# Row groups for the spread products, a new order at the seam of layers 0 and 1, and head sums turned by transposes

**Trace summary.** One profiled execution on the slowest core, in us unless ns is written; L12 is line 12 of the kernel. 1 busy time (PEld: TensorE's weight loads), 2 busy tenths in 40 slices (PEclk: granted clock), 3 DMA queues, 4 the chain that ended last, 5 costly groups with the idle time before them and its releaser, 6 DMA issues.

```text
span 1983.8 us, 39740 instructions
## 1 busy us (share of the span) xinstructions
PE 1940.0 (98%) x14592; PEld 1512.2 (76%) x14592; DVE 1664.3 (84%) x3398; ACT 1516.2 (76%) x2065; POOL 1077.1 (54%) x707
## 2 busy tenths in 40 slices
PE   8999989998999999998999999999999999999998
PEld 3444478886999999998777787778777877787776
DVE  4999888998888888887788888888888888888886
ACT  0000157767788788786499999999999999999997
POOL 1322235333888888888654655556464555555520
PEclk9999989999999999999999999999999999999999
DMA  9988889978888888886633232233232232322300
GB/s 352 334 298 304 293 295 350 357 274 277 297 277 287 299 275 289 295 276 210 214 99 99 76 93 80 73 101 90 77 91 75 90 100 65 101 74 81 100 14 7
DMA packets 121869, 368.94 MB, mean 186 GB/s; under 512 B 10992, under 2 KB 36336, under 8 KB 121680
## 3 DMA queue, kind: packets, MB, share of 16 engines
q1 hardware_dynamic: 120816, 364.37, 54.8%
q0 software_dynamic: 720, 1.97, 0.3%
q10 hardware_dynamic: 144, 0.07, 0.0%
HBM read 355.88 MB, written 10.49 MB: 185 GB/s over the span
## 4 chain that ended last, share of the span: by engine, by line
PE 83%; DVE 8%; POOL 3%; ACT 2%; issue 2%; SPq 1%; DMA 1%; DVEq 0%; ACTq 0%; POOLq 0%
PE turned L885 22%; PE pair L868 13%; PE sums L902 12%; PE pair L666 9%; PE turned L738 5%; DVE low L1424 4%; PE pair L628 3%; PE pair L629 3%; PE pair L630 3%; PE turned L755 1%; PE turned L754 1%; PE turned L763 1%; PE sums L755 1%; PE sums L754 1%; PE sums L763 1%
## 5 line engine op out<-in xcount | busy, mean ns | idle before, releaser
L885 PE MATMUL turned<-ident,score 128*128 128x128 f32 x4096 | 523.2, 273 | 1.5 <-ACT probt L1147 1.5
L1138 ACT ACTIVATE score<-score,negmax 128x2048 f32<-128x2048 f32 x256 | 514.5, 2017 | 7.8 <-DVE negmax L1685 7.8
L885 PEld LDWEIGHTS turned<-ident,score 128*128 128x128 f32 x4096 | 471.5, 141 | 57.0 <-ACT score L1138 1.5
L1147 ACT COPY probt<-turned 128x512 f32<-128x512 f32 x832 | 430.9, 601 | 28.3 <-PE turned L885 28.1
L1264 POOL TENSOR_TENSOR mix_lo<-mix,mix_hi 128x512 fp32r<-128x512 f32 x248 | 316.6, 1298 | 89.1 <-ACT mix_hi L1065 89.0
L868 PE MATMUL pair<-keys,qs 128*128 128x512 f32 x1024 | 337.6, 431 | 4.0 <-DVE qmax L1672 3.1
L1672 DVE CUSTOM_DVE_ANT_0 score<-pair,mask 128x1024 f32<-128x1024 f32 x256 | 305.1, 1220 | 33.8 <-PE pair L868 32.7
L1672 DVE CUSTOM_DVE_ANT_0 score<-pair,xb 128x1024 f32<-128x1024 f32 x256 | 305.2, 1220 | 32.4 <-PE pair L868 32.1
L1310 POOL TENSOR_SCALAR mask<-rows 128x1024 bf16<-128x1024 f32 x64 | 232.5, 3633 | 86.9 <-DMA rows<-in_adj_rows 83.8
L1310 POOL TENSOR_SCALAR xb<-rows 128x1024 bf16<-128x1024 f32 x64 | 232.4, 3631 | 66.5 <-DMA rows<-in_adj_rows 63.3
L902 PE MATMUL sums<-probt,xa 128*32 128x256 f32 x4096 | 247.4, 382 | 0.0
(11 more groups left out here) (159 smaller groups left out, 3337.0 us busy)
## 6 DMA issues: line engine op xcount, KB each, us to landing
rows<-in_adj_rows SPq DMA_DIRECT2D x256, 512.0 KB, 4.7
raw<-in_adj_cols SPq DMA_DIRECT2D x127, 1024.0 KB, 5.2
cols<-in_adj_cols SPq DMA_DIRECT2D x128, 512.0 KB, 3.8
qs<-q_dram SPq DMA_DIRECT2D x128, 64.0 KB
q_dram<-q_out SPq DMA_DIRECT2D x8, 512.0 KB, 7.3
rest_in<-rest_dram SPq DMA_DIRECT2D x16, 256.0 KB, 6.6
xa<-in_x SPq DMA_DIRECT2D x8, 256.0 KB, 10.0
keep_xt<-in_x_t SPq DMA_DIRECT2D x8, 256.0 KB, 5.1
```

The costliest lines, as they stand in the source:

```text
L885: mm = pe.transpose(turned[slot][:, m * P:(m + 1) * P], score[s % 2][:, t * P:(t + 1) * P], ident[:, :])
L1138: act.activation(score[s % 2][:, m], score[s % 2][:, m], ACT.Exp, bias=negmax3[:, s % 2:s % 2 + 1], accum_out=den3[:, h, half_, i:i + 1]). ...
L1147: act.copy(probt[:, 4 * q:4 * q + 4, i * P:(i + 1) * P], turned[bank_no[STEPS * jj + s, q] % 3][:, :].rearrange("p (m n) -> p m n", m=4))\
```

**Old kernel.**

| | before |
|---|---|
| time, median of 3 runs | 1987.8 us (1986.02 to 1988.23) |
| the profiled execution's own time | 1985.61 us |
| its span | 1983.8 us |
| granted TensorE clock, mean | 0.994 |
| TensorE busy | 1940.0 us (98%) |
| VectorE busy | 1664.3 us (84%) |
| ScalarE busy | 1516.2 us (76%) |
| GpSimd busy | 1077.1 us (54%) |
| stretch 240 to 280 us | TensorE 34.27 us, granted clock 0.87, DMA share 0.78 |
| stretch 280 to 320 us | TensorE 40.00 us, granted clock 1.00, DMA share 0.99 |
| stretch 960 to 1000 us | TensorE 36.03 us, granted clock 0.96 |
| stretch 1400 to 1440 us | TensorE 40.00 us, VectorE 33.09, ScalarE 38.80 |

**Computes.**

```python
x = _layernorm(x + gnn0(x, adj))   # relu((inv_deg * A' @ x) @ W.T + b)
x = _layernorm(x + gnn1(x, adj))   # relu(adj @ (x @ kernel) + bias)
x = _layernorm(x + gnn2(x, adj))   # diffusion + cosine attention
x = _layernorm(x + gnn3(x, adj))   # below
...
q = (x @ Wq + bq).reshape(n, H, C)
k = (x @ Wk + bk).reshape(n, H, C)
v = (x @ Wv + bv).reshape(n, H, C)
attn = jnp.einsum('nhc,mhc->hnm', q, k) / np.float32(np.sqrt(C))
mask = adj == 0.0
neg = jnp.where(mask[None], -jnp.inf, attn)
m = jnp.max(neg, axis=-1, keepdims=True)
e = jnp.where(mask[None], 0.0, jnp.exp(neg - jnp.where(all_inf, 0.0, m)))
denom = jnp.sum(e, axis=-1, keepdims=True)
alpha = e / jnp.where(denom == 0.0, 1.0, denom)
out = jnp.einsum('hnm,mhc->hnc', alpha, v)
...
beta = jax.nn.sigmoid(jnp.concatenate([out, x_r, out - x_r], axis=-1) @ Wb)
return beta * x_r + (1.0 - beta) * out
```

**Change tried.** The spread products read only the 32 rows of their head, in row groups, and go over the heads for the high part and then for the low part; TensorE waits once for all four banks. ScalarE takes three of the four spread results out instead of two. At the seam, ScalarE's cast of layer 0's last rows (`x1_high(NC - 1)`) stands ahead of quad 7 instead of quad 4, and VectorE's `normed` and `x1_low` stand behind quads 4 and 6 instead of 3 and 4. VectorE's `mix_low` in layer 2 is called at other places of its step. In layer 3 the order of transposes, value products and scores is new, VectorE takes quads 1 and 5 of even steps and quad 2 of odd ones (before: 1, 5 and 6 of even ones), the product with `stack` is replaced by two transposes into the other half of the `sums` bank, and VectorE adds the four groups with one reduction and divides with one multiplication.

```diff
--- before.py
+++ after.py
@@ -120,7 +120,6 @@
         x2_lo = sb("x2_lo", [P, N], F32R)
         x2_hi = sb("x2_hi", [P, N], F32R)
         ident = sb("ident", [P, P])
-        stack = sb("stack", [P, C])
         ones = sb("ones", [P, 1])
         w0 = sb("w0", [D, D])
         w1 = sb("w1", [D, D])
@@ -237,6 +236,7 @@
         res3 = sb("res3", [P, HW], F32, l3)
         out3 = sb("out3", [P, HW], F32, l3)
         dot_o = sb("dot_o", [P, HT, D], F32, l3)
+        group_sum = sb("group_sum", [P, HT, C], F32, l3)
         qmax3 = sb("qmax3", [P, 2, NQ + 1], F32, l3)
         negmax3 = sb("negmax3", [P, 2], F32, l3)
         den3 = sb("den3", [P, HEADS, 2, HT], F32, l3)
@@ -252,7 +252,7 @@
         N_EARLY = 3
         alpha0_in = sem("alpha0_in")
         late_in = sem("late_in")
-        N_LATE = 14
+        N_LATE = 13
         keep_in = [sem(f"keep_in{b}") for b in range(2)]
         setup_dve = sem("setup_dve")
         setup_act = sem("setup_act")
@@ -333,6 +333,7 @@
         headt_out = sem("headt_out")
         head_nat = sem("head_nat")
         dinv_chain = sem("dinv_chain")
+        group_done = sem("group_done")
         att_done = sem("att_done")
         dots_done = sem("dots_done")
         diff_pool = sem("diff_pool")
@@ -352,7 +353,7 @@
         FIN2 = 6
         RN = 4
         FIN3 = 8
-        PPA, PPD = 4, 6
+        PPA, PPD = 5, 5
         PPM = 8
 
 
@@ -371,9 +372,9 @@
 
         STEPS = HEADS * HT
         QUADS = NT // 4
-        TURNS = (((2, 2), (2, 0), (2, 1), (2, 4), (2, 3), (2, 6), (2, 5), (1, 2), (1, 0), (2, 7), (1, 6), (1, 1), (1, 3), (1, 4), (1, 5)),
-                 ((2, 7),))
-        DVE_QUADS = ((1, 5, 6), ())
+        TURNS = (((2, 2), (2, 1), (2, 4), (2, 6), (2, 5), (1, 2), (2, 3), (2, 7), (1, 0), (1, 6), (1, 4), (1, 1), (1, 3), (1, 7)),
+                 ((2, 5), (1, 0)))
+        DVE_QUADS = ((1, 5), (2,))
         turn_no, turn_at, n_act, n_dve = {}, [], 0, 0
         for step in range(STEPS * HC + 3):
             for lag, q in TURNS[step % 2]:
@@ -503,7 +504,7 @@
                 if q == 6 and j + 1 < NC:
                     load_keep(j + 1)
                 if (j, q) == (NC, 0):
-                    for t, name in ((stack, "stack"), (w1, "w1"), (wv, "wv"), (ws, "ws"), (wq, "wq"),
+                    for t, name in ((w1, "w1"), (wv, "wv"), (ws, "ws"), (wq, "wq"),
                                     (wk, "wk"), (bq, "bq"), (bk, "bk")):
                         load_late(t[:, :], a[name])
                     for t, name in ((bias1, "b1"), (bias_v, "bv"), (bias_s, "bs")):
@@ -578,7 +579,7 @@
                 sp.wait_ge(pp_dve, PPD * j + 3)
                 sp.dma_start(q_dram[:, :, CW * j:CW * j + CW].rearrange("w p n -> p w n"),
                              q_out[b][:, :, :].bitcast(F32)).then_inc(q_saved[b], 16)
-                sp.wait_ge(pp_dve, PPD * j + 6)
+                sp.wait_ge(pp_dve, PPD * (j + 1))
                 sp.dma_start(rest_dram[0, 2 * j:2 * j + 2, :, :].rearrange("c p n -> p c n"),
                              skip_out[b][:, :].rearrange("p (c n) -> p c n", c=2)).then_inc(skip_saved[b], 16)
                 if j + 2 < HT * NQ:
@@ -830,18 +831,20 @@
                 if j == 0:
                     pe.wait_ge(spread_done, 1)
                 pe.wait_ge(pp_dve, PPD * j + 1)
-                for h in range(HEADS):
-                    if j > 0 and h == 1:
-                        pe.wait_ge(pp_act, PPA * (j - 1) + 4)
-                    if j > 0 and h > 1:
-                        pe.wait_ge(pp_dve, PPD * (j - 1) + 2 + h)
-                    for w in range(2):
-                        mm = pe.matmul(spread_to[h], spread[:, h, w, :], k_out[j % 2][:, w, :], start=(w == 0), stop=(w == 1))
-                    mm.then_inc(pp_mm, 1)
+                if j > 0:
+                    pe.wait_ge(pp_act, PPA * j)
+                    pe.wait_ge(pp_dve, PPD * (j - 1) + 4)
+                for w in range(2):
+                    for h in range(HEADS):
+                        rows_h = slice(C * h, C * h + C)
+                        mm = pe.matmul(spread_to[h], spread[rows_h, h, w, :], k_out[j % 2][rows_h, w, :],
+                                       start=(w == 0), stop=(w == 1))
+                        if w == 1:
+                            mm.then_inc(pp_mm, 1)
                 if j == 0:
                     pe.wait_ge(fin2, FIN2 * HC)
                 else:
-                    pe.wait_ge(pp_dve, PPD * (j - 1) + 6)
+                    pe.wait_ge(pp_dve, PPD * j)
                 rows(j, turned[2], ws)
 
             for tau in range(N_TAU):
@@ -891,7 +894,7 @@
                 h = g % HEADS
                 for q in quads:
                     if q == 0:
-                        wait(pe, att_done, HT * (HEADS * jj + g))
+                        wait(pe, att_done, HEADS * jj + g)
                     at = counts(jj, (HT * g, HT * g + 1), (q,))
                     if "act" in at:
                         pe.wait_ge(ev_a, at["act"])
@@ -907,9 +910,9 @@
             def head_natural(jj, g):
                 gg = HEADS * jj + g
                 pe.wait_ge(headt_out, gg + 1)
+                wait(pe, att_done, gg)
                 for i in range(HT):
-                    mm = pe.matmul(sums[:, C * i:C * i + C], headt[:, i * P:(i + 1) * P], stack[:, :],
-                                   start=True, stop=True)
+                    mm = pe.transpose(sums[:, HW + i * P:HW + (i + 1) * P], headt[:, i * P:(i + 1) * P], ident[:, :])
                 mm.then_inc(head_nat, 1)
 
             def step3(jj, s):
@@ -934,26 +937,30 @@
                         head_natural(jj, h - lag)
 
                 if i == 0:
-                    turns(2, (2, 0))
-                    products(2, (3, 4, 5, 6, 7))
+                    turns(2, (2, 1))
+                    products(2, (3, 4, 5, 6))
                     scores(0)
-                    turns(2, (1, 4, 3))
+                    turns(2, (4, 6))
                     scores(1)
-                    turns(2, (6, 5))
+                    turns(2, (5,))
+                    turns(1, (2,))
+                    turns(2, (3,))
+                    products(2, (7,))
                     scores(2)
-                    turns(1, (2, 0))
                     turns(2, (7,))
+                    turns(1, (0, 6))
+                    scores(3)
+                    turns(1, (4, 1))
                     natural(2)
-                    turns(1, (6, 1))
-                    scores(3)
-                    turns(1, (3, 4, 5))
+                    turns(1, (3, 7))
                 else:
                     scores(0)
                     scores(1)
-                    turns(2, (7,))
+                    turns(2, (5,))
                     products(1, (0, 1, 2))
                     scores(2)
                     scores(3)
+                    turns(1, (0,))
 
             pe.wait_ge(pp_act, PPA * NC)
             pe.wait_ge(pp_dve, PPD * NC)
@@ -1022,7 +1029,7 @@
 
             for j in range(NC):
                 for q in range(NQD):
-                    if q == 4 and j == 0:
+                    if q == 7 and j == 0:
                         x1_high(NC - 1)
                     split_high(1, j, q)
                     if q == 2 and j > 0:
@@ -1121,7 +1128,7 @@
                 act.activation(q_out[c][:, 0, :], turned[0][:, :], ACT.Identity, bias=bq[:, :]).then_inc(pp_act, 1)
                 if j + 1 < NC:
                     x3t_out(j + 1)
-                for h in range(2):
+                for h in range(3):
                     act.wait_ge(pp_mm, PPM * j + 4 + h)
                     act.copy(keys[h][:, CW * j:CW * j + CW], spread_to[h]).then_inc(pp_act, 1)
 
@@ -1169,19 +1176,20 @@
                 if (jj, s) == (0, 1):
                     projections_over(act)
                 if i == 0:
+                    out(2, (2,))
                     exp(0)
+                    out(2, (4, 6))
+                    exp(1)
+                    out(2, (3, 7))
+                    out(1, (0,))
                     head_sums(2)
-                    out(2, (4, 3))
+                    out(1, (6, 4))
+                else:
+                    out(2, (1, 3, 7))
+                    exp(0)
+                    out(2, (5,))
                     exp(1)
-                    out(1, (2, 0))
-                    out(2, (7,))
-                    out(1, (6, 1))
-                else:
-                    out(2, (3, 4, 5))
-                    exp(0)
-                    exp(1)
-                    out(2, (7,))
-                    out(1, (2, 0))
+                    out(1, (0,))
                 if s == 4 and tile(jj, -1):
                     act.wait_ge(dots_done, 4 * jj)
                     act.activation(dots[:, 2, :], dots[:, 1, :], ACT.Exp, scale=-1.0).then_inc(gate_act, 1)
@@ -1311,7 +1319,7 @@
                                        ALU.is_equal, ALU.mult).then_inc(mask_done, 1)
 
             def residual3(jj):
```

(33 more changed lines are left out.)

**Estimate beforehand.** Prediction: TensorE alone bounds the attention stage, half of the span. Seam -5, projections -7 and attention +11 sum to -1 us, 1987 us, lowered to 1985.5 us for a partly hidden changeover; range 1970 to 2002 us.

**Outcome.** New time over old: 1.0021, so close to no change.

| | before | after |
|---|---|---|
| median, 20 runs each | 1988.07 us (1985.46 to 1990.26) | 1992.01 us (1984.95 to 1994.39) |
| profiled execution, its span | 1985.61 us, 1983.8 us | 1994.34 us, 1992.5 us |
| TensorE, VectorE, ScalarE busy | 1940.0, 1664.3, 1516.2 us | 1942.6, 1692.0, 1532.0 us |
| first and last load of head-sum weights on TensorE | 1020.9 and 1974.6 us | 1022.3 and 1983.0 us |
| layer 3, from its first score weights to the end of the span | 994.9 us | 1005.7 us |

The ratio is 1.0021, with a 95% interval from 1.0015 to 1.0028: slower by 4 us. The profiled execution after is 2.3 us above the median of its kernel, so the spans differ by more (8.7 us) than the medians. From the first to the last head sums it takes 953.7 us before and 960.7 after, 7.0 us more.

A forecast was written before the change was run, and what follows sets the result against it.

The forecast's parts named there:

- faster as the likeliest outcome: Whole kernel: chance 0.42 of faster by over 0.2%, 0.30 of within 0.2%, 0.28 of slower by over 0.2%.
- Projections, 7 us saved because ScalarE and VectorE have room: Projection blocks: spread products in four row groups take 0.85 us instead of 1.75, 0.9 us by 8 blocks, 7 us saved.
- Seam of layers 0 and 1, 5 us gained: Layer 0/1 seam: a 3.2 us TensorE wait and perhaps 2.5 us of slow clock go; 5 us of 6 counted.
- Layer 2, no term: Layer 2: the prediction counted three touched stages, attention, seam and projection, and gave no time for layer 2.
- Layer 3, 0.18 us more a head, 11 us in all: Attention heads: one more changeover costs 0.34 us, cheaper head sums save 0.15; net +0.18 a head, +11 us over 64.
- 1.5 us taken off because the changeover may be partly hidden: Attention changeover: may be partly hidden, so the summed 1987 us was lowered to 1985.5 us.
- The way to the slower side: transpose banks and ScalarE make TensorE wait 0.25 us a head, 2001 us: Attention: little spare ScalarE time and three transpose banks handed on in new order make TensorE wait 0.25 us more a head.
- VectorE's longer reduction "fits": Attention, VectorE: the longer reduction for the head sums fits before the next head's values.

**Why the prediction was wrong.**

The prediction was 1985.5 us, with faster as the likeliest outcome; the kernel took 1992.0 us and was 4 us slower. The main cause of the slowdown is layer 3, and in it the new order: alone, with the old head sums, it made the kernel 20.3 us slower (ratio 1.0102). The cheaper head sums gave more than half of it back, and the layer 3 part as a whole cost 7.5 us (1.0038). That loss was foreseen. What failed is the gain that was to pay for it: 12 us from the seam and the projections, of which the rest of the change alone gave 2.4 us (0.9988).

- **Projections, 7 us saved because ScalarE and VectorE have room.** This step failed. The eight spread products did fall, by more than estimated (from 1.75 to 0.67 us a block), but the stretch became only 2.0 us shorter (45.5 us for 47.5; 1.7 and 0.7 in the two other kernels with these projections). The store of `q_out` was not looked at. It has two buffers, its median time to landing was 7.3 us before and 7.6 after, and ScalarE had waited for TensorE at this place. With a faster TensorE it waited 11.1 us for these stores, and two of them, of 8.68 and 9.74 us, stand in the chain of waits.
- **Seam of layers 0 and 1, 5 us gained.** Mis-sized. The 3.2 us wait for a high part went, but layer 1 became 2.9 us shorter, not 5: in the 40 us behind the seam TensorE was busy 37.96 us for 40.00, waiting for VectorE's low parts and for layer 1's own norm.
- **Layer 2, no term.** The prediction counted three stages, but `mix_low` moved in layer 2 as well and the load of the unit matrices went. From the end of layer 1 to the projections it took 500.7 us before and 501.9 after. With the seam, the projections and `mix_low` changed and the load kept it took 504.6; with only layer 3 changed and the load gone, 497.0. So this stretch moved by several us either way, as single executions show it, and why is not known.
- **Layer 3, 0.18 us more a head, 11 us in all.** Right in mechanism and sign: one more changeover between value products and whole-array products, against cheaper head sums. Most heads went from 15.26 to 15.38 us, 0.12 us more and not 0.18, which is 7 to 8 us. The new order alone raised the head by 0.29 us (the estimate was 0.34), and two transposes for the product with the unit matrices lowered it by 0.18 (15.56 to 15.38; the estimate was 0.15). All of layer 3 nevertheless became 10.8 us longer in the profile. That the 11 us are met so closely is in part luck: some 2 us come from eleven heads that took 15.46 to 15.68 us, and 1.4 from the way to the first head sums, which no term covered. (The kernel with layer 3 changed alone has 10.3 us more in layer 3 and 3.7 less in layer 2 in its profile, which fits its 7.5 us.) The Trainium skill says in TensorEngine Tiling (Array Packing), section Tiling Modes, that a change of tiling mode drains TensorE; this trace agrees, with 0.66 against 0.47 us for two score products behind value products in column groups of 32.
- **1.5 us taken off because the changeover may be partly hidden.** No row bore this out. In nearly all heads TensorE made up the whole chain of layer 3, before and after.
- **The way to the slower side: transpose banks and ScalarE make TensorE wait 0.25 us a head, 2001 us.** In the kernel after, TensorE waits 0.5 us in all for ScalarE's copies. The 4 us of slowdown did not come this way. The danger was real in a neighbouring order: with quad 7's products joined to the others, a changeover was saved and the kernel still took 13.7 us more than before, with ScalarE's exponents and copies in the chain and 8.7 us of waits of TensorE for those copies.
- **VectorE's longer reduction "fits".** True. In the old order the same head sums did cost 3.4 us, but not by the reduction: the multiplication behind it took 0.85 us or more instead of 0.28 in 14 of 64 heads, and these heads took 15.8 us for 15.23. With the reduction left out and the multiplication reading from PSUM, no multiplication was long and the kernel was 7.8 us faster than with it.

What stays open: the slow clock at the start of layer 3. The granted clock was at the 1.2 GHz level from 986.8 to 1000.5 us, where before it was so from 995.9 to 999.3. From first scores to first head sums it took 35.5 us for 32.0. Of these 3.5 us, 2.1 come with the new order of layer 3, which puts the head sums later (34.1 us with layer 3 changed alone). That leaves 1.4 us; with layer 3 as before, 10.2 us of slow clock went with only 0.4 us. That a less busy TensorE brought the slow clock is not shown: the kernel with quad 7's products joined had the same projections and only 29.38 us of TensorE work in 960 to 1000 us, and no slow clock there. The `q_out` store was seen in the waits of three kernels, and was not tried with a third buffer.

**What to carry to other kernels.**

Where the chain of waits is one engine throughout, its time can be added up from the pieces, and a changeover of TensorE between whole-array and 32-wide products is a piece of its own (0.3 us here, 64 times). Savings outside such a stretch have to be checked for the next limit, which here, by the waits, was not an engine but the double-buffered store behind one. Two parts of a change need not add: the order alone cost 20.3 us and the head sums alone 3.4, but together 7.5. And when a chain changes once in four heads, it pays to look at what differs in that head before blaming an instruction that is in all of them: here it was one multiplication that took three times as long.

**What the runs showed of the hardware.**

- Four row groups of 32 rows ran the eight 512-column spread products in 0.67 us, where whole-array products took 1.75: 2.6 times as fast, the changeovers included.
- VectorE's multiplication of 128x64 by the inverse sums, with both inputs in SBUF, takes 0.28 us, and up to 1.10 us when it starts just behind the start of a GpSimd instruction that makes a mask from SBUF (128x1024, 3.63 us). In the profiles of the four kernels with it (the kernel after, layer 3 changed alone, the new head sums alone, quad 7's products joined), all 31 that started 0.09 to 0.83 us behind such a start ended 1.16 to 1.19 us behind it. Those that started before it or with it, or 0.94 us or more behind it under the same mask, took 0.27 to 0.29 us. Two from the kernel with the new head sums in the old order:

```profile
1407.73 0.85 DVE L1723 TENSOR_TENSOR att<-group_sum,dinv 128x64 f32<-128x64 f32 x1
...
1423.53 0.27 DVE L1723 TENSOR_TENSOR att<-group_sum,dinv 128x64 f32<-128x64 f32 x1
```

```profile
1403.69 7.36 POOL L1311 TENSOR_SCALAR xb<-rows 128x1024 bf16<-128x1024 f32 x2
...
1418.42 7.33 POOL L1311 TENSOR_SCALAR mask<-rows 128x1024 bf16<-128x1024 f32 x2 [7.37 <-DMA rows<-in_adj_rows]
```

Each GpSimd line holds two instructions, so the second ones start at about 1407.4 and 1422.1 us: 0.3 us ahead of the long multiplication, and 1.4 us ahead of the short one. The same multiplication with one input in PSUM took 0.28 us at most in all 64 heads. The Trainium skill says in SBUF — State Buffer, section Who interferes with whom, that a VectorE instruction with two SBUF inputs contends with a GpSimd instruction that reads SBUF. These traces agree that the two contend, and show it in the first 1.2 us of the GpSimd instruction only.
